# Queries less their maximum: an add by VectorE in place of a TensorE product and a ScalarE copy

## The chip, the cores and the metric

The kernel runs on all 8 cores of one Trainium2 chip, one batch element (512 tokens of 128 features) on each core; the cores do not talk to each other. The metric is the device time of the slowest core in microseconds (us), from launch to the end of its last output transfer. Engines are called PE (TensorE), DVE (VectorE), ACT (ScalarE) and POOL (GpSimd); SP (SyncE) issues the transfers.

## The reference

A macaron block: half a feed-forward step, attention, and half a feed-forward step again, each on a layer norm of the running sum.

```python
x = x + 0.5 * ffn(layernorm(x))      # E=16 experts, top 2, plus one shared expert
x = x + attn(layernorm(x))           # 16 heads of 8 features, causal
x = x + 0.5 * ffn(layernorm(x))
# ffn:  scores = softmax(x @ Wg.T); top 2 weights cw
#       h = u * silu(g) per expert;  z = sum_e cw_e * (h_e @ W2_e);  plus the shared expert
# attn: q, k rotated (xpos); scores = q.k / sqrt(128), causal mask, softmax, times v, then Wo
```

Shapes are x (8, 512, 128), sixteen experts with 64 hidden features and a shared one with 128, all in float32.

## The kernel before, in words

**Tiling.** A core's 512 tokens are two halves `h` of 256. Each feed-forward step is run on each half, which gives four runs `n` (0 and 1 before attention, 2 and 3 behind it). A run has 9 chunks of 128 hidden features in 5 units `u`: `gate_up` and `other_up` (L351: a float32 product as three products of rounded parts), `gate` (ACT, silu), `products` (DVE), `spread_weights` (PE, L342: routing weights spread over the hidden features), `weighted` (POOL, L852, or DVE, L1314) and `ffn_down` (PE, L383).

**Attention.** Queries and keys are rotated by DVE (L1339, L1340), the two terms are added (`add_rotated`, L1353), split into a rounded high part (`high`, ACT) and a low part (`low`, L1357), and laid out by `select` (PE, L434, L438) as strips of 32 rows, four heads to a group `g`, four groups a half. `stack` copies them to `stacked[h][g]` (columns 0 to 255 queries, 256 to 511 keys). Each strip holds three times eight rows of q and two rows in which the queries have zeros and the keys ones. For every group, the kernel first multiplies queries and keys (`max_products`, L459, with the mask added at L469) and DVE takes the maximum of each query (`maxima`, L1377, L1378 for half 0, L1380 for half 1). POOL splits this negative maximum into two bfloat16 parts (`maxima_parts`, L871, L873), and `less_maximum` turns them into the two spare rows. Then the same product is made again with these rows in place (`scores`, L508), now less the maximum, and ACT takes the exponential (`exps`, L1067). POOL clears what lies above the diagonal (`keep`, L860), `values` (L570) multiplies with the values, `outputs` copies, `turn` (L580) transposes, `normalise` divides. Half 1 looks at the keys of both halves (`side` 0 and 1).

**less_maximum before.** Three products into one PSUM bank: an identity product (L488) that copies the query rows of `stacked`, and two (L491) that transpose the maxima's parts and add them. ACT copies the result to `q_less` (`less_copy`, L1060).

```python
mm(bank[:, 0:HALF], rounded[:, 0, :], stacked[h][:, g, 0:HALF], start=True, stop=False, ...)   # L488
last = mm(bank[:, i * P:(i + 1) * P], m_parts[h][:, g, i, :], c["ident_bf"], start=False, ...)  # L491
nc.scalar.copy(q_less[:, g, :], bank_of["less", h, g][:, 0:HALF])                               # L1060
```

**Order.** Each engine has one instruction stream, written out by hand call by call (PE from `keep_warm(11, bank=0)` on, and the lists at the ends of the POOL, ACT and DVE parts). An engine works strictly in that order, and waits on semaphores; PE claims one of 8 PSUM banks with each call and waits until the bank's previous content was read. `fill` (L608) and `keep_warm` (L602) are products on PE whose results nobody reads. SP issues all input transfers at the start, in this order: x of half 0, up weights in pieces with x of half 1 among them, selectors, down weights (`c_downs`), late weights, rotation rows.

## Time and profile before

| | |
|---|---|
| time, three runs | 107.65 us median (107.22 to 113.05) |
| the profiled execution: its own time | 107.95 us |
| its span on the slowest core (core 0) | 106.2 us |
| spans of the other cores | 103.8 to 105.1 us |
| PE busy in the span | 98.0 us (92%), 1226 products |
| DVE, ACT, POOL busy | 75.7, 65.7, 46.1 us |
| the chain that ended last | PE 69%, DMA 12%, DVE 7%, ACT 4%, SP's queue 4% |

The span runs from the first to the last instruction of a core. A matmul's busy time includes its latency, so PE's share is not its fill; the distance from start to start of two products is what one costs in a row. The same holds for DVE and ACT, where an instruction's record is somewhat longer than its distance to the next.

### The profile page before, as it was taken

How to read it: one execution, taken by the hardware profiler on the slowest of the kernel's cores; microseconds unless marked ns; L12 is line 12 of the kernel's file. 1: busy time of each engine (PE TensorE's matmuls, PEld its weight loads, DVE VectorE, ACT ScalarE, POOL GpSimd, SP SyncE). 2: the span in 40 equal slices, each digit the busy share in tenths (PEclk: the TensorE clock that was granted, in tenths of full speed). 3: DMA queues.
4: the chain of work that ended last, by engine and by line, in shares of the span. 5: the costliest groups of instructions: out<-in, count | busy, mean ns of one | idle time of the engine just before them, and what ended most of it. 6: DMA issues, size and time to landing. Idle time of an engine off the chain costs nothing.

```text
span 106.2 us, 3123 instructions; the slowest of 8 cores (103.8 to 106.2 us)
## 1 busy us (share of the span) xinstructions
PE 98.0 (92%) x1226; PEld 79.9 (75%) x1226; DVE 75.7 (71%) x206; ACT 65.7 (62%) x125; POOL 46.1 (43%) x93
## 2 busy tenths in 40 slices
PE   5989973999999999989989999999999999999991
PEld 2367953999999975776757575756785999999990
DVE  5556399554848579999999979788723573776951
ACT  5165961796590271696666895978998932696200
POOL 7514751459799121232723444271458483220000
PEclk9999999999999999999999999999999999999999
DMA  2899998400000000000000000000000000000101
GB/s 66 165 218 280 317 162 182 99 9 0 0 3 6 0 0 6 3 0 6 0 0 6 0 6 0 6 0 3 0 6 0 0 6 0 0 0 0 49 6 49
DMA packets 2558, 4.42 MB, mean 42 GB/s; under 512 B 368, under 2 KB 1520, under 8 KB 2416
## 3 DMA queue, kind: packets, MB, share of 16 engines
q1 hardware_dynamic: 2544, 4.22, 16.9%
q8 instruction: 10, 0.16, 0.7%
q14 instruction: 4, 0.03, 0.1%
HBM read 3.96 MB, written 0.26 MB: 40 GB/s over the span
## 4 chain that ended last, share of the span: by engine, by line
PE 69%; DMA 12%; DVE 7%; ACT 4%; SPq 4%; issue 2%; POOL 0%; POOLq 0%
PE ps L351 19%; PE ps L383 15%; DMA c_downs<-in_downs 12%; PE ps L570 9%; PE ps L459 4%; DVE neg_max L1380 4%; PE ps L508 4%; PE ps L342 3%; PE ps L394 3%; PE ps L608 2%; PE ps L469 2%; PE ps L580 2%; ACT probs_a L1067 1%; PE ps L321 1%; PE ps L311 1%
## 5 line engine op out<-in xcount | busy, mean ns | idle before, releaser
L351 PE MATMUL ps<-xf_parts,up_parts 128*128 128x256 f32 x216 | 30.3, 289 | 0.2 <-POOL up_parts L842 0.2
L351 PEld LDWEIGHTS ps<-xf_parts,up_parts 128*128 128x128 f32 x216 | 27.0, 189 | 0.8 <-POOL up_parts L842 0.7
L383 PE MATMUL ps<-c_downs,hid 128*128 128x128 f32 x144 | 18.1, 275 | 1.8 <-DMA c_downs<-in_downs 1.8
L383 PEld LDWEIGHTS ps<-c_downs,hid 128*128 128x128 f32 x144 | 17.1, 192 | 2.1 <-DVE product L1305 2.0
L1380 DVE TENSOR_REDUCE neg_max<-ps 128x2 f32<-128x768 f32 (+1 forms) x16 | 16.7, 1085 | 1.5 <-PE ps L469 1.3
L852 POOL TENSOR_TENSOR hid<-product,spread 128x512 f32<-128x512 f32 x10 | 12.7, 1284 | 10.3 <-ACT spread L1033 10.0
L1067 ACT ACTIVATE probs_b<-ps 128x1024 f32<-128x1024 f32 (+1 forms) x16 | 14.1, 921 | 2.6 <-PE ps L508 2.5
L1305 DVE TENSOR_TENSOR product<-ps,act 128x512 f32<-128x512 f32 x16 | 10.8, 686 | 3.0 <-PE ps L351 2.7
L1041 ACT ACTIVATE act<-ps 128x512 f32<-128x512 f32 (+1 forms) x20 | 10.6, 561 | 1.7 <-PE ps L351 1.6
L459 PE MATMUL ps<-stacked 32*128 32x256 f32 (+1 forms) x96 | 9.4, 315 | 1.0 <-DVE neg_max L1380 0.3
L508 PE MATMUL ps<-q_less,stacked 32*128 32x256 f32 (+1 forms) x96 | 9.4, 305 | 0.4
L459 PEld LDWEIGHTS ps<-stacked 32*128 32x128 f32 x96 | 6.1, 183 | 3.9 <-issue 3.2
L1033 ACT COPY spread<-ps 128x512 f32<-128x512 f32 x10 | 5.9, 599 | 4.8 <-PE ps L342 4.8
L508 PEld LDWEIGHTS ps<-q_less,stacked 32*128 32x128 f32 x96 | 6.4, 183 | 2.1 <-issue 1.5
L570 PE MATMUL ps<-probs_b,v_aug 128*32 128x256 f32 (+1 forms) x128 | 7.5, 358 | 0.0
L877 POOL TENSOR_TENSOR rstd<-var,minus_half 128x2 f32<-128x2 f32 x6 | 4.2, 705 | 7.4 <-DVE var L1226 7.2
L1067 ACT ACTIVATE probs_a<-ps 128x768 f32<-128x768 f32 x8 | 6.4, 811 | 1.0 <-PE ps L508 0.5
L860 POOL TENSOR_SCALAR_AFFINE_SELECT probs_a<-probs_a 128x512 f32<-128x512 f32 x8 | 4.9, 636 | 4.6 <-ACT probs_a L1067 4.6
L871 POOL CAST m_parts<-neg_max 128x8 bf16<-128x8 f32 x8 | 1.8, 225 | 11.8 <-DVE neg_max L1380 6.0
L860 POOL TENSOR_SCALAR_AFFINE_SELECT probs_b<-probs_b 128x512 f32<-128x512 f32 x8 | 4.9, 636 | 4.3 <-ACT probs_b L1067 4.3
L602 PE MATMUL ps<-probs_a 128*128 128x512 bf16 x15 | 5.5, 520 | 1.2 <-DVE probs_a L1397 1.2
L469 PE MATMUL ps<-eye_bf,mask_t 32*128 32x32 bf16 x256 | 6.3, 174 | 0.0
(116 smaller groups left out, 174.0 us busy)
## 6 DMA issues: line engine op xcount, KB each, us to landing
c_rows<-in_rows SPq DMA_DIRECT2D x1, 1026.0 KB, 16.4
probs_b<-in_w_up SPq DMA_DIRECT2D x4, 256.0 KB, 5.5
c_downs<-in_downs SPq DMA_DIRECT2D x1, 576.0 KB, 12.3
c_late<-in_late SPq DMA_DIRECT2D x1, 512.0 KB, 14.0
c_selectors<-in_selectors SPq DMA_DIRECT2D x1, 320.0 KB, 9.4
x_all<-in_x SPq DMA_DIRECT2D x2, 128.0 KB, 5.0
probs_b<-in_w_up SPq DMA_DIRECT2D x1, 128.0 KB, 3.7
out<-x_all SPq DMA_DIRECT2D x1, 128.0 KB, 1.9
```

What stands on the lines that cost most here:

```text
L351: last = mm(bank[:, i * HALF:(i + 1) * HALF], up_parts[a][:, ch, side, :], xf_parts[n][:, b, :], start=(e == 0), stop=(e == len(UP_TERMS) ...
L383: last = mm(out, hid[:, k % HID_SLOTS, j * HALF + i * P:j * HALF + (i + 1) * P], c["w_down"][:, UNITS[u][j], :], start=first, stop=(u == N ...
L459: mm(two[:, s, col:col + n], stacked[h][rows, g, at * P:(at + 1) * P], stacked[kh][rows, g, HALF:HALF + n], start=(step == 0), stop=False, ...
L469: last = mm(two[:, s, diag + b * ROWS:diag + (b + 1) * ROWS], mask_t[rows, b, :], eye_bf[rows, :], start=False, stop=True, skip_group_chec ...
L508: last = mm(two[:, s, col:col + HALF - q0], stacked[side][rows, g, HALF + j % 2 * P:HALF + (j % 2 + 1) * P], q_less[rows, g, q0:HALF], sta ...
L570: last = mm(bank[32 * hh:32 * hh + 32, q0:HALF], v_aug[kh][:, j % 2, g * GH + hh, :], probs(h, g, kh)[:, hh, col:col + HALF - q0], start=( ...
L852: nc.gpsimd.tensor_tensor(hid[:, k % HID_SLOTS, :], product[:, k % PRODUCT_SLOTS, :], spread[:, place % SPREAD_SLOTS, :], ALU.mult).then_i ...
L860: nc.gpsimd.affine_select(out=blocks, in_=blocks, compare_op=ALU.is_ge, fill=0.0, base=0, pattern=[[0, 4], [1, P]], channel_multiplier=-1) ...
L1041: nc.scalar.activation(act[:, k % ACT_SLOTS, 0:w], bank_of["gate", n, u][:, 0:w], ACT.Silu).then_inc(s_act, 1)
L1067: nc.scalar.activation(probs(h, g, side)[:, 2 * p:2 * p + 2, 0:w], bank_of["scores", h, g, side, p][:, :, 0:w], ACT.Exp).then_inc(s_p[p], 1)
L1305: v.tensor_tensor(out, bank_of["up", n, u][:, 0:w], act[:, k % ACT_SLOTS, 0:w], ALU.mult).then_inc(s_prod, 1)
L1380: v.tensor_reduce(out[:, i], two[:, :, 0:(3 + i) * P], AX.X, ALU.max, negate=True).then_inc(s_max[p], 1)
```

## The change

`less_maximum` keeps only the two products that turn the maxima's parts. A new DVE step `less` adds PSUM's result and the query rows of `stacked` and writes `q_less`. The copy by ACT goes, as does the copy of the identity into `rounded` by POOL.

```diff
@@ PE, less_maximum
-                mm(bank[:, 0:HALF], rounded[:, 0, :], stacked[h][:, g, 0:HALF], start=True, stop=False, skip_group_check=True)
                 wait(s_mp, group(h, g) + 1)
                 for i in range(HT):
-                    last = mm(bank[:, i * P:(i + 1) * P], m_parts[h][:, g, i, :], c["ident_bf"], start=False, stop=True,
-                              skip_group_check=True)
+                    last = mm(bank[:, i * P:(i + 1) * P], m_parts[h][:, g, i, :], c["ident_bf"], start=True, stop=True)
@@ POOL
-                copy(rounded[:, 0, :], ident[:]).then_inc(s_rounded, 1)
+            def add_rotated(h): ...    # the same code as DVE's, called for h=1
+            def low(h): ...            # the same code as DVE's, called for h=1
@@ ACT
-            def less_copy(h, g): ...   # with its 8 calls
@@ DVE
+            def less(h, g):
+                dve.wait_ge(s_stack[h][g], 1)
+                if h:
+                    for p in range(2):
+                        dve.wait_ge(s_sc[p], e_place(0, g, 0) + 1)
+                dve.wait_ge(s_less_ps, group(h, g) + 1)
+                v.tensor_tensor(q_less[:, g, :], bank_of["less", h, g][:, 0:HALF], stacked[h][:, g, 0:HALF].bitcast(F32),
+                                ALU.add).then_inc(s_less, 1)
```

The order of all four streams is written anew. The transfers stay as they are. The parts of it that the prediction speaks of, first on PE ahead of the first `ffn_down`:

```diff
             gate_up(0, 4, bank=2)
-            weights_t(0, bank=3)
-            other_up(0, 4, bank=4)
-            spread_weights(0, 1, bank=3)
-            ffn_down(0, 0, bank=0)
+            turned_mask(bank=3)
+            weights_t(0, bank=5)
+            other_up(0, 4, bank=0)
+            spread_weights(0, 1, bank=6)
+            spread_weights(0, 2, bank=4)
+            spread_weights(0, 3, bank=1)
+            spread_weights(0, 4, bank=5)
+            ffn_down(0, 0, bank=3)
```

PE from the last maximum product on, before and then after:

```diff
-            two_max((1, 3, 0, 1), (1, 3, 1, 1), banks=(6, 2))
-            scores(1, 2, 0, 0, bank=0)
-            values(1, 1, 1)
-            turn(1, 0, bank=5)
-            two_scores((1, 2, 1, 0), (1, 2, 1, 1), banks=(2, 0))
-            values(1, 2, 0, bank=4)
-            less_maximum(1, 3, bank=6)
-            features(4, bank=7)
-            turn(1, 1, bank=5)
-            two_scores((1, 3, 0, 1), (1, 3, 0, 0), banks=(2, 0))
+            max_and_scores((1, 3, 0, 1), (1, 2, 1, 1), banks=(6, 2))
+            scores(1, 2, 0, 0, bank=4)
+            values(1, 1, 1)
+            scores(1, 2, 1, 0, bank=2)
+            features(4, bank=1)
+            less_maximum(1, 3, bank=4)
+            turn(1, 0, bank=5)
+            two_scores((1, 3, 0, 0), (1, 3, 0, 1), banks=(6, 2))
+            values(1, 2, 0, bank=0)
```

DVE from the values of half 0 to the first maximum of half 1 (new order), and POOL over the same stretch:

```
DVE:  norm_stats(3) with_eps(3) values_copy(0) norm_rest(3) maxima(0,0,1) maxima(0,0,0) maxima(0,1,0)
      less(0,0) rotate(1,0) maxima(0,1,1) rotate(1,1) maxima(0,2,1) values_copy(1) less(0,1) maxima(0,2,0)
      maxima(0,3,1) maxima(0,3,0) stack(1,1) stack(1,3) less(0,2) less(0,3) maxima(1,0,1,0) ...
POOL: fill_selections inverse_root(3) maxima_parts(0,0) maxima_parts(0,1) add_rotated(1) keep(0,0,1) low(1)
      keep(0,0,0) keep(0,1,0) maxima_parts(0,2) maxima_parts(0,3) keep(0,1,1) ...
```

At the end of this stretch of DVE the new order is `maxima(1,3,0,0)`, the statistics of norm 4, `less(1,2)`, `maxima(1,3,1,0)`, `maxima(1,3,1,1)`, `norm_rest(4)`, `maxima(1,3,0,1)`, `less(1,3)`; before, `norm_rest(4)` stood behind the last maximum. `strip_identities` (DVE, L1344 and L1346) moves from the very start to between `products(1,2)` and `products(1,3)`, `up_low(0)` ahead of `norm_rest(0)`, and `ones_rows`, `fill_selections`, `zero_values(1)` and `zero_maxima` to other places on POOL. There are 11 fills in attention, as before, at other places.

## Rows read from the trace of the kernel before

**Rows 1.** Spans and granted clocks by core: a core of the other die.

```profile
core 4: 103.8 us, clock 1.000
```

**Rows 2.** Timeline of PE, core 0: start, length, instructions, idle before.

```profile
17.54 0.68 PE L383 MATMUL ps<-c_downs,hid 128*128 128x128 f32 x4 [1.75 <-DMA c_downs<-in_downs]
```

**Rows 3.** Timelines of PE and DVE, core 4.

```profile
15.17 0.61 PE L383 MATMUL ps<-c_downs,hid 128*128 128x128 f32 x4
37.06 0.42 DVE L1377 TENSOR_REDUCE neg_max<-ps 128x2 f32<-128x256 f32 x1 [0.38 <-PE ps L469]
101.49 0.29 DVE L1326 SCALAR_TENSOR_TENSOR x_all<-ps,x_all 128x128 f32<-128x128 f32 x1 [0.15 <-PE ps L383]
```

**Rows 4.** Chain that ended last, core 0, in order of time: start, length, what.

```profile
18.22 0.22 PE ps L342 x2
...
19.77 0.34 PE ps L419 x16
...
57.26 0.28 PE ps L491 x2
...
62.26 0.12 PE ps L488
...
67.00 0.32 PE ps L488
...
72.66 1.00 PE ps L570 x16
...
74.38 0.22 PE ps L580 x2
...
103.93 0.29 DVE x_all L1326
```

**Rows 5.** Busy time by engine in four stretches of attention, core 0: their sum.

```profile
sum 36.20, PE 34.41 PEld 24.37 DVE 33.31 ACT 25.77 POOL 12.96; mean PE 8.60 PEld 6.09 DVE 8.33 ACT 6.44 POOL 3.24
```

**Rows 6.** Groups of instructions: count, busy, mean ns.

```profile
L1250 DVE TENSOR_TENSOR xf_parts<-ps,xf_parts 128x256 fp32r<-128x256 f32 x4 | 1.7, 425 | 3.7 <-ACT xf_parts L1015 3.6
L1060 ACT CAST q_less<-ps 128x256 fp32r<-128x256 f32 x8 | 3.0, 375 | 2.7 <-PE ps L491 2.6
L852 POOL TENSOR_TENSOR hid<-product,spread 128x512 f32<-128x512 f32 x10 | 12.7, 1284 | 10.3 <-ACT spread L1033 10.0 <-DVE product L1305 0.3
```

**Rows 7.** Timeline of DVE in attention, core 0.

```profile
37.11 0.43 DVE L1320 SCALAR_TENSOR_TENSOR x_all<-ps,x_all 128x256 f32<-128x256 f32 x1 [0.59 <-PE ps L383]
38.62 0.42 DVE L1368 TENSOR_TENSOR v_aug<-ps,c_late 128x256 f32<-128x256 f32 x1
38.96 0.16 DVE L1226 TENSOR_SCALAR var<-mv 128x2 f32<-128x2 f32 x1
39.51 0.42 DVE L1377 TENSOR_REDUCE neg_max<-ps 128x2 f32<-128x256 f32 x1 [0.39 <-PE ps L469]
46.23 0.69 DVE L1353 TENSOR_TENSOR rotated<-rot_a,rot_b 128x512 f32<-128x512 f32 x1
52.35 7.05 DVE L1380 TENSOR_REDUCE neg_max<-ps 128x2 f32<-128x768 f32 x7
70.81 2.36 DVE L1380 TENSOR_REDUCE neg_max<-ps 128x2 f32<-128x1024 f32 x2 [0.30 <-PE ps L469]
73.08 0.59 DVE L1235 TENSOR_SCALAR xn<-x_all,mv,rstd 128x128 f32<-128x128 f32 x2
```

**Rows 8.** Timeline of ACT and PE around two of the score products, core 0.

```profile
45.15 1.51 ACT L1067 ACTIVATE probs_a<-ps 128x768 f32<-128x768 f32 x2
...
74.67 0.51 PE L508 MATMUL ps<-q_less,stacked 32*128 32x256 f32 x8
```

**Rows 9.** Timelines of DVE and POOL, core 0: one DVE instruction beside one of POOL.

```profile
27.97 1.05 DVE L1235 TENSOR_SCALAR xn<-x_all,mv,rstd 128x128 f32<-128x128 f32 x2
31.09 1.41 DVE L1305 TENSOR_TENSOR product<-ps,act 128x512 f32<-128x512 f32 x2 [1.47 <-PE ps L351]
27.62 1.06 POOL L894 COPY w_heads<-c_late 128x512 f32<-128x512 f32 x1
```

More of the change, by code:

```diff
@@ L679, in _ @@
[L679 to L683 removed]
+            fill(1, bank=5)
+            two_max((0, 0, 1, 0), (0, 0, 0, 0), banks=(6, 4))
+            max_scores(0, 1, 0, 0, bank=0)
+            features(3, bank=3)
+            fill(1, bank=6)
+            queries(1, bank=6)
+            less_maximum(0, 0, bank=7)
+            max_scores(0, 1, 1, 0, bank=2)
@@ new lines, in _ @@
+            scores(0, 2, 0, 1, bank=0)
+            max_scores(1, 0, 1, 1, bank=6)
+            turn(0, 0, bank=4)
+            values(0, 1, 0, bank=5)
+            max_and_scores((1, 0, 0, 0), (0, 3, 0, 1), banks=(2, 0))
+            max_scores(1, 0, 0, 1, bank=6)
+            fill(1, bank=4)
+            scores(0, 2, 0, 0, bank=4)
+            max_scores(1, 1, 0, 0, bank=0)
+            fill(1, bank=2)
+            fill(1, bank=2)
+            turn(0, 1, bank=2)
+            max_and_scores((1, 1, 1, 0), (0, 3, 0, 0), banks=(4, 6))
@@ new lines, in _ @@
+            less_maximum(1, 0, bank=3)
+            max_scores(1, 1, 0, 1, bank=0)
+            values(0, 2, 0, bank=2)
+            max_and_scores((1, 1, 1, 1), (1, 0, 0, 0), banks=(6, 4))
+            values(0, 3, 0, bank=3)
+            max_scores(1, 2, 1, 0, bank=0)
+            scores(1, 0, 0, 1, bank=4)
+            turn(0, 2, bank=2)
+            fill(1, bank=3)
+            turn(0, 3, bank=3)
+            max_and_scores((1, 2, 0, 0), (1, 0, 1, 1), banks=(6, 0))
+            max_scores(1, 2, 1, 1, bank=4)
@@ new lines, in _ @@
+            turn(1, 3, bank=5)
+            other_up(2, 1, bank=2)
+            weights_t(2, bank=3)
+            heads_t(1, bank=5)
+            gate_up(2, 2, bank=6)
+            spread_weights(2, 1, bank=3)
+            project(1, bank=7)
+            gate_up(2, 3, bank=0)
+            ffn_down(2, 0, bank=1)
+            other_up(2, 2, bank=3)
+            spread_weights(2, 2, bank=4)
+            other_up(2, 3, bank=5)
+            gate_up(2, 4, bank=6)
+            features(5, bank=4)
+            other_up(2, 4, bank=0)
@@ L1053, in stack @@
                 nc.scalar.copy(stacked[h][:, g, :], bank_of["rows", h, g]).then_inc(s_stack[h][g], 1)
-            def less_copy(h, g):
-                sc.wait_ge(s_less_ps, group(h, g) + 1)
-                if h:
-                    for p in range(2):
-                        sc.wait_ge(s_sc[p], e_place(0, g, 0) + 1)
-                nc.scalar.copy(q_less[:, g, :], bank_of["less", h, g][:, 0:HALF]).then_inc(s_less, 1)
             def exps(h, g, side, p):
@@ L1429, in _ @@
             products(1, 2)
+            strip_identities()
             products(1, 3)
```

407 lines of the change are left out of this document (187 added, 220 removed).

## The prediction

> **What bounds the kernel now.** I read the cores first. Core 0 is the slowest with its 106.2 us, core 4 has 103.8 us at full clock [rows 1], so core 0 sets the time, and what it does differently counts. On PE's timeline the first product with the down weights comes at 17.54 us on core 0, behind 1.75 us of idling for their transfer [rows 2]; on core 4 it comes at 15.17 us with no wait listed [rows 3]. The first maximum on DVE is at 39.51 us on core 0 [rows 7] and 37.06 us on core 4, the last add at 103.93 us [rows 4] and 101.49 us [rows 3]: 2.45 us apart there and 2.44 us at the end. So a shift made before attention passes unshortened to the end, and one taken away there will too.
>
> Next the chain of waits. It runs on PE from 17.5 us to the first strips, changes between ACT, PE and DVE in attention, with DVE's maxima last of all; from 57.26 us on it is on PE down to the last add [rows 4]. That says PE bounds from 57 us on. But the stretches of attention show how near the second engine is: in 36.20 us DVE is busy for 33.31 us, ACT for 25.77 and POOL for 12.96 [rows 5]. DVE has 2.9 us of idle time from 37.0 to 73.2 us. PE's 34.41 us there contain 11 fills, whose place something useful or nothing could take. The change puts work on DVE, in just this stretch. Behind it comes some 29 us of feed-forward, in which PE has no gap to speak of: the score products of the last group start at 74.67 us [rows 8], the last add 29.26 us later [rows 4].
>
> **The sum, against the profiled execution** (107.95 us, its span 106.2 us, 1.75 us around it; the median of the runs is 0.3 us lower).
>
> *A. Ahead of the down weights: -1.0 us.* The idle 1.75 us [rows 2] is to hold three more spreads, 0.22 us each, and the turned mask, 0.34 us [rows 4]: 3 x 0.22 + 0.34 = 1.0 us less to do behind 17.54 us. The mask needs the selectors, as the transposed weights behind it did before. The transfers stay as they are, so the end of the wait does too. Bounds: nothing (the banks or the routing weights come late), and the whole gap, 1.75 us. It is worth something on core 0 and little on core 4, which is well ahead.
>
> *B. From `residual(1)` to the end of the last maximum: +0.05 us.* Before: 37.11 to 70.81 + 2.36 = 73.17 us, 36.06 us [rows 7]. DVE's `less` is not in the trace; the nearest row has the same form, a 256-wide PSUM operand with an SBUF one, written as fp32r: 425 ns [rows 6]. From start to start such an add costs 0.34 us (38.62 to 38.96) [rows 7]. Seven of the eight stand ahead of the last maximum: 7 x 0.34 = 2.4 us; at full length they would be 3.0 us. `norm_rest(4)` comes in ahead too: 0.59 us recorded, less the 0.08 us by which the add's record exceeds its distance, 0.5 us. Out go `add_rotated(1)`, 0.69 us recorded, so 0.6 us [rows 7], and `low(1)`, which I take at the same, as its shape is the same. Net: 2.4 + 0.5 - 1.2 = +1.7 us of DVE work, so some 33.3 + 1.7 = 35.0 us [rows 5].
>
> What remains of 2.9 us idle? I followed the new lists of DVE, POOL, PE and ACT against each other from 36.1 us on, with these durations. DVE first waits 0.5 us at `norm_rest(3)` for POOL's root, now asked ahead of any maximum. `less(0,0)` is ready as soon as the third maximum ends, about 41.8 us. POOL's chain for half 1 follows: `add_rotated(1)` and `low(1)` take 1.28 us each there, by the 128x512 multiply of POOL [rows 6], for 0.69 on DVE, so their chain is 1.2 us longer; but `rotate(1,1)` ends near 44.6 us, the add is first in POOL's queue, and the strips come at about 49.0 us. Behind `low(1)` two keeps are queued ahead of `maxima_parts(0,2)` and `(0,3)`, and DVE waits for these with `less(0,2)` and `less(0,3)`, so the first maximum of half 1 starts at about 51.2 us, against 52.35 us [rows 7]. From there the list is DVE work end to end; each `less` has at least two maxima between it and the one that it needs, time enough for POOL and PE. PE, freed of the identity products, has more slack than DVE. I leave 1.1 us idle, the 0.5 of the root and some 0.6 around the strips: 35.0 + 1.1 = 36.1 us. Bounds: 0 left (-1.1 us), and the 2.9 us of before (+1.8 us).
>
> *C. The products and the copy that go: 0.* An identity product takes 0.12 to 0.32 us of the chain [rows 4]; 8 of them, 1.0 to 2.6 us; I take the middle, 1.8. In the stretch where DVE has no gap, PE waits for it, and this becomes waiting. ACT's 8 copies, 3.0 us [rows 6], leave an engine with 10 us idle there [rows 5]. The price of the path from the last maximum to the score products is kept as well: before 73.17 to 74.67 us, 1.5 us [rows 7, 8], with ACT's 375 ns copy in it; now with DVE's 425 ns add [rows 6] in its place. If the cover goes (PE bound after all), the 1.8 us are a gain, the first rival.
>
> *D. The tail: +1.2 us.* In the new list `values(1,2,0)` and `turn(1,1)` stand behind the last group's score products, before ahead of them. They cost 1.00 and 0.22 us [rows 4]. PE has this much more to do behind `less(1,3)`, and it has no gap to hide it in: 29.26 + 1.22 = 30.5 us. `features(4)` ahead is as before. Bounds: 0.9 us (if the longer of the two runs without its latency) and 1.5.
>
> *E. Moved without a price.* `up_low(0)` ahead of `norm_rest(0)` makes the first norm some 0.8 us later, hidden by the wait for x of half 1. The constants on POOL move into its idle time. `strip_identities` moves to DVE's stretch near 30 us. There one DVE instruction that copies from SBUF stretched: the pair of `xn` took 1.05 us beside POOL's copy from 27.62 to 28.68 us [rows 9], where the same pair takes 0.59 us elsewhere [rows 7]. So the strip copy may last as long as POOL's multiply beside it, 1.28 us more. It is covered by DVE's 1.47 us wait for PE ahead of `products` [rows 9]; gone that cover, up to 1.3 us would come on top ahead of attention.
>
> The Trainium skill, page SBUF - State Buffer, section Who interferes with whom, gives the rule: GpSimd and VectorE's two-port or two-SBUF-input instructions exclude each other, while a VectorE instruction with one SBUF input at most does not. The stretched `xn` agrees. By the rule `less`, with PSUM as its other input, is not stretched, and the sum stays; were it stretched by a whole POOL instruction each time, the sum would be up to 7 x 1.28 = 9 us higher.
>
> Sum: -1.0 + 0.05 + 0 + 1.2 = +0.25 us. Profiled time 108.2 us; median 107.65 + 0.25 = 107.9 us.
>
> **Rivals.**
> 1. *PE bounds attention and the work taken off it counts.* For it: the chain is on PE from 57.26 us. Against it: DVE's 35.0 us of work, which stop the 1.8 us of C from counting in full: B with no idle time is -1.1 us in place of +0.05, and the sum is -1.0 - 1.1 + 1.2 = -0.9 us, 106.75 us. Chance 0.22. With D hidden as well it is -2.1 us or more, 105.5 us; that needs gaps in the tail that the trace has not: 0.08.
> 2. *POOL's queue takes the place of what was removed, and the kernel is slower.* If the first exponentials of half 0 come as late as before (45.15 us [rows 8]), POOL waits for them in `keep(0,0,1)`, ahead of `low(1)`: its keep ends at 46.6 or later, and every later part of half 1 follows. `low(1)` then ends at 48.8 us, the strips come at 50.8, and behind `low(1)`, two keeps and the parts of the maxima DVE starts half 1 at 52.8 us, 1.6 us later than in B. Sum +1.85 us, 109.5 us; with POOL's later parts delaying one more `less`, 0.4 us more, 109.9 us. It decides if `low(1)` starts behind 47.5 us. For it: POOL takes 1.28 us where DVE takes 0.69. Against it: `less(0,0)` is ready two us ahead of the copy of before. Chance 0.2, of it half above 2%.
> 3. *The gap ahead of the down weights is not filled*, since `spread_weights(0,3)` and `(0,4)` wait for banks: A is 0 and the sum +1.25 us, 108.9 us. Chance 0.1.
>
> **Numbers.** My forecast, 107.9 us, has the remaining 0.4. The range reaches from 106.4 us (below rival 1 by some 0.4 us, as the lowest run is below the median) to 109.6 us (rival 2), and leaves out the 0.08 below and 0.1 above. About 2% (2.15 us) is what a measurement of this kernel can tell from no change: faster 0.08, slower 0.1, the rest, 0.82, within.
>
> **What would show it.** A: PE's wait for the down weights under 0.9 us on core 0, and `select(0)` near 36.1 us. B: DVE over 95% busy in attention, each add near 425 ns, the last maximum's end near 72.2 us, maxima of half 1 from 51.2 us. C: PE's gaps in attention grow. D: from the last group's score products to the last add 30.5 us. Rival 2: `low(1)` on POOL behind 47.5 us. Wrong would be a last maximum before 71 us or a tail under 29.5 us.

## The result, and the profile after

The changed kernel takes 119.46 us (119.16 to 120.17, four executions). The kernel before took 107.22 and 107.65 us beside it, and 113.05 and 117.68 us in two further executions; such disturbed executions are left out of every ratio below. The ratio is 1.117, 95% interval 1.109 to 1.125. I had forecast 107.9 us, 106.4 to 109.6, "same", and given "slower" 0.1. The sum said +0.25 us; the measured difference is +11.8 us.

The views are read in the order of the prediction. First the cores of the profiled execution (span, mean granted clock):

```profile
core 0: 116.0 us, clock 0.834
core 1: 116.6 us, clock 0.834
core 2: 106.5 us, clock 1.000
core 3: 105.3 us, clock 1.000
core 4: 116.2 us, clock 0.837
core 5: 116.5 us, clock 0.828
core 6: 106.4 us, clock 1.000
core 7: 106.9 us, clock 1.000
```

Two kinds of core run the same program: at the full clock in 105.3 to 106.9 us, at a mean of 0.83 in some 116.3 us. The slow ones come in pairs, 0 with 1 and 4 with 5. In the other three executions 8, 4 and 6 cores were slow, always in such pairs. Core 0 before had 1.000 throughout. So there are two results to explain: about 10 us of clock on some cores, and some 2 us on the others.

The busy time of the engines in stretches of core 1 shows when the clock changed. A row has the stretch and its length, the busy time (and instructions) of PE, PEld (TensorE's weight loads), DVE, ACT and POOL, and then the granted clock, the DMA share and GB/s:

```profile
8.00:10.00 2.00, 1.78 (x15) 1.81 (x16) 1.43 (x6) 1.77 (x7) 1.82 (x4) 1.00 0.94 286
10.00:12.00 2.00, 2.00 (x19) 2.00 (x18) 1.21 (x8) 1.98 (x5) 2.00 (x2) 1.00 1.00 329
12.00:13.00 1.00, 1.00 (x11) 1.00 (x10) 0.72 (x5) 0.99 (x4) 0.62 (x1) 1.00 1.05 348
13.00:14.00 1.00, 1.00 (x10) 1.00 (x9) 0.93 (x7) 0.41 (x1) 0.00 (x0) 0.87 1.09 290
14.00:16.00 2.00, 2.00 (x30) 1.74 (x29) 1.97 (x7) 1.10 (x3) 0.70 (x1) 0.81 1.12 187
...
72.00:115.00 43.00, 41.63 (x411) 36.12 (x403) 23.60 (x76) 24.72 (x47) 13.42 (x22) 0.81 0.02 4
```

The granted clock is 1.00 up to 13 us and 0.81 from 14 us to the end. It falls neither in attention, where the change of the computation is, nor behind a gap of PE: PE has been fully busy since 10 us. PE's timeline on core 1 (start, length, instructions, idle before) shows with what:

```profile
6.88 1.03 PE L600 MATMUL ps<-probs_a 128*128 128x512 bf16 x4
8.22 0.59 PE L321 MATMUL ps<-c_first,xf 128*128 128x16 f32 x4 [0.31 <-ACT xf L1025]
8.66 6.18 PE L351 MATMUL ps<-xf_parts,up_parts 128*128 128x256 f32 x48
14.77 0.45 PE L419 MATMUL ps<-c_selectors 128*32 128x128 bf16 x16
```

and the same stretch of core 0 of the kernel before:

```profile
7.16 1.01 PE L351 MATMUL ps<-xf_parts,up_parts 128*128 128x256 f32 x6
8.01 0.60 PE L602 MATMUL ps<-probs_a 128*128 128x512 bf16 x2
8.78 5.30 PE L351 MATMUL ps<-xf_parts,up_parts 128*128 128x256 f32 x42 [0.16 <-POOL up_parts L842]
```

The 48 float32 products of the first up weights now follow on each other without a break. That alone doesn't decide it for a core: in this execution all eight cores have the unbroken run, and four of them kept the clock, core 3 among them:

```profile
7.33 6.08 PE L351 MATMUL ps<-xf_parts,up_parts 128*128 128x256 f32 x48
```

Before, two `keep_warm` (products of zeros, L602, in the changed kernel L600; their rows carry the tile's name `probs_a`) stood behind the sixth. The new list has all four of them ahead of the logits. That move is part of the change, but neither the parts of the order shown above nor the prediction name it.

**The 2 us on the cores at full clock.** Core 3's windows, from `residual(1)` to the first maximum, to the first maximum of half 1, to the end of the last maximum, and from the last group's score products to the last add:

```profile
33.92:36.96 3.04, 2.78 (x69) 2.25 (x69) 2.27 (x9) 1.56 (x3) 0.69 (x1) 1.00 0.00 0
36.96:49.58 12.62, 11.32 (x212) 8.13 (x210) 12.26 (x28) 7.26 (x11) 5.97 (x13) 1.00 0.01 3
49.58:71.01 21.43, 20.36 (x379) 14.27 (x381) 20.59 (x36) 14.17 (x20) 8.34 (x17) 1.00 0.01 3
72.69:103.03 30.34, 30.21 (x302) 27.65 (x302) 17.55 (x64) 17.65 (x37) 10.64 (x17) 1.00 0.02 6
```

From `residual(1)` to the end of the last maximum it is 71.01 - 33.92 = 37.09 us, where it was 36.06 [rows 7]: +1.03. From there to the score products it is 72.69 - 71.01 = 1.68, where it was 1.50 [rows 7, 8]: +0.18. The tail takes 30.34 us for 29.26 [rows 4]: +1.08. Together +2.3 us.

The same three stretches on core 1 at 0.81 take 39.2, 1.7 and 34.7 us, and its `residual(1)` comes 4.8 us later than core 3's (38.71 to 33.92). Of this 1.3 us were there at the first up product (8.66 to 7.33), ahead of the fall. Core 1 ends 11.4 us behind core 3: 4.8 + 2.2 + 0 + 4.4, of which some 10 us belong to the clock. So the clock costs most where PE bounds, in the two feed-forward steps, and little in attention, where DVE does.

### The profile page after: what moved, and what is told of

Its sections match the earlier page's. It is cut to its first block, busy times and chain, and to the rows that moved or that the text cites. A ratio compares the mean times of both kernels' runs of the same rounds, so it can differ in the third digit from the quotient of the medians.

```text
span 116.5 us, 3110 instructions; the slowest of 8 cores (105.3 to 116.6 us)
## 1 busy us (share of the span) xinstructions
PE 110.9 (95%) x1218; PEld 91.1 (78%) x1218; DVE 76.9 (66%) x212; ACT 63.5 (55%) x117; POOL 49.0 (42%) x94
## 4 chain that ended last, share of the span: by engine, by line
PE 86%; DVE 4%; DMA 3%; issue 1%; SPq 1%; ACT 1%; POOL 1%; DVEq 0%
PE ps L351 25%; PE ps L383 17%; PE ps L568 10%; PE ps L459 7%; PE ps L506 5%; PE ps L394 4%; PE ps L342 4%; DMA probs_b<-in_w_up 3%; PE ps L469 2%; PE ps L606 2%; PE ps L578 2%; PE ps L321 2%; PE ps L490 1%; DVE q_less L1390 1%; PE ps L592 1%
## 5 line engine op out<-in xcount | busy, mean ns | idle before, releaser
L351 PE MATMUL ps<-xf_parts,up_parts 128*128 128x256 f32 x216 | 33.7, 308 | 0.0
L351 PEld LDWEIGHTS ps<-xf_parts,up_parts 128*128 128x128 f32 x216 | 30.0, 212 | 0.4 <-issue 0.2
L383 PE MATMUL ps<-c_downs,hid 128*128 128x128 f32 x144 | 21.5, 309 | 0.0
L383 PEld LDWEIGHTS ps<-c_downs,hid 128*128 128x128 f32 x144 | 20.4, 223 | 0.5 <-issue 0.3
L459 PE MATMUL ps<-stacked 32*128 32x256 f32 (+1 forms) x96 | 12.0, 348 | 0.3 <-DVE q_less L1390 0.3
L506 PE MATMUL ps<-q_less,stacked 32*128 32x256 f32 (+1 forms) x96 | 11.0, 333 | 0.6 <-DVE q_less L1390 0.5
L459 PEld LDWEIGHTS ps<-stacked 32*128 32x128 f32 x96 | 8.1, 215 | 3.9 <-issue 2.5
L506 PEld LDWEIGHTS ps<-q_less,stacked 32*128 32x128 f32 x96 | 7.6, 211 | 2.6 <-issue 2.3
L568 PE MATMUL ps<-probs_b,v_aug 128*32 128x256 f32 (+1 forms) x128 | 8.6, 407 | 0.0
L1316 DVE TENSOR_TENSOR hid<-product,ps 128x512 f32<-128x512 f32 x6 | 4.0, 681 | 3.6 <-PE ps L342 3.5
```

Of the source, the lines that this page charges most:

```text
L351: last = mm(bank[:, i * HALF:(i + 1) * HALF], up_parts[a][:, ch, side, :], xf_parts[n][:, b, :], start=(e == 0), stop=(e == len(UP_TERMS) ...
L383: last = mm(out, hid[:, k % HID_SLOTS, j * HALF + i * P:j * HALF + (i + 1) * P], c["w_down"][:, UNITS[u][j], :], start=first, stop=(u == N ...
L459: mm(two[:, s, col:col + n], stacked[h][rows, g, at * P:(at + 1) * P], stacked[kh][rows, g, HALF:HALF + n], start=(step == 0), stop=False, ...
L506: last = mm(two[:, s, col:col + HALF - q0], stacked[side][rows, g, HALF + j % 2 * P:HALF + (j % 2 + 1) * P], q_less[rows, g, q0:HALF], sta ...
L568: last = mm(bank[32 * hh:32 * hh + 32, q0:HALF], v_aug[kh][:, j % 2, g * GH + hh, :], probs(h, g, kh)[:, hh, col:col + HALF - q0], start=( ...
```

## The experiments

Two theories stood at the start. **Clock theory:** the new first part makes the clock fall, whatever attention does, because the products of zeros no longer break the run. **Attention theory:** the new attention (less work on PE, more on DVE and POOL) costs it. A third asked whether the filled gap ahead of the down weights (part A) was to blame, since it makes PE denser too. A "fall to 0.81" is a core whose mean clock is 0.78 to 0.84. The kernel before, run 52 times beside these experiments, is the measure for all counts of falls below: one of its executions had such a fall (116.32 us, cores 6 and 7 at 0.83).

### Which half of the change: old_first and new_first

old_first is the changed kernel, with the part ahead of attention in all four lists (PE's up to `ffn_down(1, 4)`) as before. new_first is the reverse: the kernel before with its `less_maximum`, ACT's copy and its attention, and the new part ahead. On PE the edit of new_first begins like this; old_first has it the other way round:

```diff
             features(0, bank=0)
             keep_warm(1, bank=1)
             keep_warm(1, bank=1)
+            keep_warm(1, bank=1)
+            keep_warm(1, bank=1)
             logits(0, bank=1)
             gate_up(0, 0, bank=2)
             other_up(0, 0, bank=0)
-            keep_warm(1, bank=3)
-            keep_warm(1, bank=3)
             gate_up(0, 1, bank=3)
```

> The changed kernel with the four streams of the kernel before up to ffn_down(1,4) (PE), low(0) (DVE), inverse_root(3) (POOL) and high(0) (ACT): only attention and what follows are new. Theory 1 (the new, denser order of the first feed-forward steps makes the clock fall to 0.81 and stay): the clock is near 1.0 on all cores, as before, and the time is what the sum gives without its part A, 108 to 109.5 us. Theory 2 (the new attention, with more work side by side, holds the clock down): the clock is near 0.83 on some cores, 117 us or more.

> The kernel before with the four streams of the changed kernel in that first part, and old attention with its identity products and copies by ACT. Theory 1: clock 0.81 on half the cores or more from about 14 us on, 117 to 120 us. Theory 2: clock near 1.0 (a fall of a few us at most), 106.5 to 107.5 us, the 1.0 us of part A less than before.

old_first: 109.81 us, ratio 1.022 (1.017 to 1.028), no core at 0.81. new_first: 106.2 us in one execution, 117.9 to 121.6 us in the other four, with 2, 6, 8 and 8 cores fallen. So the fall is made by the first part alone, and the 2 us by attention and tail alone. One execution of new_first out of five had no fall, with the same unbroken run (48 products from 8.69 us on its core 0). So the program sets how often the fall comes, and not whether it comes in a given execution.

### Undoing one move: warm_back, gap_open, warm_data

warm_back edits the changed kernel so:

```diff
             keep_warm(1, bank=1)
             keep_warm(1, bank=1)
-            keep_warm(1, bank=1)
-            keep_warm(1, bank=1)
             logits(0, bank=1)
             gate_up(0, 0, bank=2)
             other_up(0, 0, bank=0)
+            keep_warm(1, bank=3)
+            keep_warm(1, bank=3)
             gate_up(0, 1, bank=3)
```

gap_open leaves these where they are and moves the mask and three spreads behind the first product with the down weights:

```diff
-            turned_mask(bank=3)
             weights_t(0, bank=5)
             other_up(0, 4, bank=0)
             spread_weights(0, 1, bank=6)
-            spread_weights(0, 2, bank=4)
-            spread_weights(0, 3, bank=1)
-            spread_weights(0, 4, bank=5)
             ffn_down(0, 0, bank=3)
+            spread_weights(0, 2, bank=4)
+            spread_weights(0, 3, bank=1)
+            spread_weights(0, 4, bank=5)
+            turned_mask(bank=7)
```

warm_data is warm_back, with four products of up weights and features, 256 wide, in place of its two products of zeros, 512 wide; nobody reads either:

```diff
-            keep_warm(1, bank=3)
-            keep_warm(1, bank=3)
+            real(4, bank=3)      # mm(bank[:, 0:HALF], up_parts[0][:, 0, 1, :], xf_parts[0][:, 0, :], ...)
```

> The changed kernel with two of the four keep_warm products ahead of logits(0) put back between other_up(0,0) and gate_up(0,1), as before. If the unbroken row of float32 products from 8.7 us on is what counts, these two products of zeros break it: fewer cores at 0.81, under 112 us. If not, 119 us as the changed kernel.

> The changed kernel with turned_mask and spread_weights(0,2) to (0,4) put back behind ffn_down(0,0), so that PE idles again for the down weights from 15.6 to about 17 us. If filling this gap is what keeps the clock down (before, cores 2 and 3 fell to 0.81 at 15 us and came back at 19 us), the clock comes back: a mean clock above 0.95 and under 112 us. If the denser row ahead of 15 us is enough by itself, 119 us.

> The changed kernel with two keep_warm ahead of logits(0), and in the place where the other two stood before, between other_up(0,0) and gate_up(0,1), four products of the same length together on real data (the first up weights and features; result unread). If what matters is that the multiplying of real data is interrupted there, the clock falls and stays at 0.81, 117 to 120 us. If only fewer products of zeros ahead of logits(0) or a later start of gate_up(0,1) matters, clock 1.0 and 110 us as with the zeros in this place.

warm_back: 110.11 us, ratio 1.028 (1.023 to 1.033), no fall in 4 executions. The two products of zeros, moved by some 1.5 us, are worth 9 us. gap_open: 121.05 us, ratio 1.128 (1.123 to 1.133), and all 6 executions fell. Its PE timeline, core 3, has the gap of before back:

```profile
16.98 0.82 PE L383 MATMUL ps<-c_downs,hid 128*128 128x128 f32 x4 [1.47 <-DMA c_downs<-in_downs]
```

but the clock had fallen ahead of it (0.93 from 13 to 14 us, 0.81 then). So here a gap behind the dense run didn't bring it back. What does is open: in the profile of the kernel before cores 2 and 3 fell to 0.81 at 15 us and were back at 1.00 by 20 us, core 3 with PE busy all the while. warm_data: 118.73 us, all 6 executions fell, and this with as much unread work in the same place. PE's timeline of core 6:

```profile
8.39 1.01 PE L351 MATMUL ps<-xf_parts,up_parts 128*128 128x256 f32 x6
9.24 0.64 PE L606 MATMUL ps<-xf_parts,up_parts 128*128 128x256 f32 x4
9.71 5.36 PE L351 MATMUL ps<-xf_parts,up_parts 128*128 128x256 f32 x42
```

Beside warm_back's, core 2, at full clock:

```profile
7.81 1.01 PE L351 MATMUL ps<-xf_parts,up_parts 128*128 128x256 f32 x6
8.66 0.61 PE L600 MATMUL ps<-probs_a 128*128 128x512 bf16 x2
8.92 5.38 PE L351 MATMUL ps<-xf_parts,up_parts 128*128 128x256 f32 x42
```

The break is about as long in both (0.61 and 0.64 us recorded), and PE waits for nothing in either. So it isn't the place or the fewer zeros ahead of the logits that keep the clock up; it is what stands in the break. The break on real data also differs in its type, float32 for bf16, and in its shape, so that it is the zeros as such is the likely reading and not shown: no run has zeros in float32 or real data in bf16 there.

The Trainium skill bears on this, page TensorE: Matmul & The Clock Gate, part The HAM clock gate, with its note on a peak-current limiter: a whole die goes to 13/16 of the clock once three of its cores run dense matmuls, the limiter depends on the data, all-zero operands don't trip it, and it lasts as long as the load. The granted 0.81 agrees with that note (13/16 is 0.8125), and the result of warm_data fits it. In one point the runs say otherwise: the clock fell on pairs of cores, with the other pair of the same die at 1.000 for the whole span (cores 2 and 3 above). The measurement decides here.

### A pause does it too, at an early place: warm_moved, up_late, both_moves, three_moves

warm_moved is the kernel before with nothing but its two `keep_warm` moved ahead of the logits, as new_first's diff shows. up_late is the changed kernel, all four `keep_warm` ahead, with two steps of other engines put back:

```diff
@@ ACT
             up_high(0)
-            up_high(1)
             feature_copy(0)
             feature_high(0)
+            up_high(1)
@@ DVE
-            up_low(0)
             norm_rest(0)
+            up_low(0)
```

both_moves is warm_moved, and ACT's `up_high(1)` moved the other way, to behind `up_high(0)`. three_moves is both_moves, and on DVE:

```diff
             route_top(0)
+            up_low(2)
             route_keys(0)
-            up_low(2)
             route_inverse(0)
```

> The kernel before with one edit: the two keep_warm products between other_up(0,0) and gate_up(0,1) stand ahead of logits(0). Theory (the products of zeros between the first float32 products decide whether the clock falls and stays): clock 0.81 from 14 to 16 us on in most executions, 113 to 121 us. Rival (the new orders of DVE, ACT and POOL in the first part are needed as well): a clock near 1.0 and 107 us, as before.

> The changed kernel, all four keep_warm ahead of logits(0), but with ACT's up_high(1) behind feature_high(0) and DVE's norm_rest(0) ahead of up_low(0), as before: POOL's low part of the second unit then comes later and PE should wait some 0.6 us for it between other_up(0,0) and gate_up(0,1), where the products of zeros stood. If any pause in the products on real data keeps the clock up: clock 1.0 in most executions, 109 to 111 us. If zeros are needed and a wait does not do: 0.81 as in the changed kernel, 119 us.

> The kernel before, with two moves alone: the two products of zeros from among the float32 products to ahead of the logits, and ACT's rounding of the second up weights (up_high(1)) ahead of the first feature copy, so that POOL's part is there in time. Theory (the fall to 0.81 of the granted clock needs only an unbroken run of these products): PE has no wait left between the first 6 and the next 42, and on some of the cores the clock falls to 0.81 by 13 to 15 us and stays: 116 to 121 us as in new_first. Rival (something else of the new order is needed too): the clock stays, 107 to 108 us.

> both_moves, and DVE splits the third piece of the up weights (up_low(2)) ahead of the routing keys, as in the changed kernel. In both_moves PE idled 0.41 us for it between the 12th and the 13th of the float32 products. Theory (an unbroken run of the float32 products makes the clock fall, whatever stands behind it): no wait is left among the 48, and in a part of the executions pairs of cores fall to 0.81, 116 to 121 us. Rival (something else of the new order is needed): no core falls to 0.81, 107 to 108 us.

warm_moved: ratio 0.998 (0.990 to 1.006), no fall to 0.81 in 10 executions. My expectation of a fall failed: with the zeros gone PE waits there for POOL's part of the up weights. Its timeline, core 3 (the view ends inside the run of 42), and then that of up_late, core 2:

```profile
7.38 0.96 PE L351 MATMUL ps<-xf_parts,up_parts 128*128 128x256 f32 x6
8.93 3.26 PE L351 MATMUL ps<-xf_parts,up_parts 128*128 128x256 f32 x25 [0.59 <-POOL up_parts L842]
```

```profile
7.57 0.96 PE L351 MATMUL ps<-xf_parts,up_parts 128*128 128x256 f32 x6
9.10 5.37 PE L351 MATMUL ps<-xf_parts,up_parts 128*128 128x256 f32 x42 [0.58 <-POOL up_parts L847]
```

up_late, the changed kernel with its four zeros ahead but that wait restored: 109.97 us, ratio 1.025 (1.012 to 1.037), no fall in 4. A pause of 0.58 us does what the two products of zeros do (0.61 us recorded). So harmless-looking moves had to come together: the zeros away, and the up weights earlier, which took away the wait that would have stood in for them. Which of up_late's two steps matters isn't separated.

Then I tried to make the kernel before fall by these moves alone. It didn't come to an unbroken run: each move uncovered the next wait, and the falls expected of both runs stayed away. both_moves (ratio 1.003, 0.995 to 1.010; no fall to 0.81 in 12) and three_moves (107.25 to 113.01 us, no ratio; none in 5) still have a pause behind the 12th product, core 4 of the first and core 0 of the second (that view ends inside the run of 36):

```profile
10.23 4.58 PE L351 MATMUL ps<-xf_parts,up_parts 128*128 128x256 f32 x36 [0.41 <-DVE top_keys L1280]
```

```profile
11.06 4.22 PE L351 MATMUL ps<-xf_parts,up_parts 128*128 128x256 f32 x33 [0.89 <-DVE top_keys L1280]
```

With a pause at the 12th the old list doesn't fall. That it would fall without one isn't shown: the only runs of old attention with an unbroken run are new_first's, and they have the whole new first part.

### How long, and where: one_zero, zeros_later, low_late

All three edit the changed kernel. one_zero is warm_back with one `keep_warm` moved in place of two. zeros_later moves two, but to another place; low_late leaves PE's list and puts DVE's `up_low(2)` behind `route_keys(0)`, as it stood before:

```diff
             other_up(0, 2, bank=1)
+            keep_warm(1, bank=6)
+            keep_warm(1, bank=6)
             gate_up(0, 3, bank=6)
```

> The changed kernel with one product of zeros put back between the 6th and 7th float32 products, three left ahead of the logits. If one is enough: 110 us, clock 1.0. If the break has to be as long as in warm_back (2) or up_late (0.58 us idle): the clock falls to 0.81 on pairs of cores, 118 to 120 us. A mix over the executions would say that the kernel stands near the edge.

> The changed kernel with the two products of zeros put between the 18th and the 19th of the float32 products, in place of between the 6th and the 7th. Theory A (what counts is that the run is broken anywhere ahead of 13 us): clock 1.0, 110 us as warm_back. Theory B (what counts is the start of the run, as by a slow rise in its first products): the clock falls, 118 to 120 us.

> The changed kernel with nothing but DVE's up_low(2) put behind the routing keys, where it stood before. PE should then idle some 0.4 us between the 12th and the 13th float32 product. Theory (a break early in the run is enough, whatever makes it): clock 1.0, 109 to 110.5 us. Rival (the break of up_late and warm_back works only between the 6th and the 7th): the clock falls, 118 to 120 us.

By the timeline the break of zeros_later came behind the 30th product, at 12 us, not the 18th as I had counted, and that of low_late behind the 18th, 0.75 to 1.38 us long, and not the 0.4 us behind the 12th that I had expected. Executions with a fall: one_zero 2 of 5 (108.6 to 110.0 us without, 119.6 with), low_late 2 of 4 (109.6 and 120.0 us), zeros_later 4 of 6 (111.7 to 120.4 us); the changed kernel 4 of 4. So with a short early break or a long late one the fall comes in some executions and not in others; the counts are too small to rank the three. Nor are two zeros behind the 6th a guarantee: first_and_warm, below, fell in 1 of 10, norm_later in 2 of 9.

### Part A alone: first_and_warm

This is new_first, with warm_back's diff on it.

> The new order of the first part with old attention, and the two products of zeros back ahead of gate_up(0,1). Theory: the clock stays at 1.0 in nearly all executions; part A is then alone: between no gain and 1.0 us, 106.3 to 107.4 us. Rival: the filled gap ahead of the down weights alone still brings the clock down in some executions.

Ratio 1.003 (0.998 to 1.009). The new first part, with its clock mended, is worth nothing; the forecast gave it 1.0 us. Its profile has both sides of that, here core 4, which is at full clock:

```profile
16.96 0.61 PE L383 MATMUL ps<-c_downs,hid 128*128 128x128 f32 x4
35.34 0.42 DVE L1320 SCALAR_TENSOR_TENSOR x_all<-ps,x_all 128x256 f32<-128x256 f32 x1
```

From the first product with the down weights to `residual(1)` it is 18.38 us. Core 4 of the kernel before has the product at 15.17 us [rows 3] and `residual(1)` at 34.67, 19.50 us apart: the work that moved ahead is gone from behind. But the first product comes 1.8 us later than there.

### The add alone, in the old order: less_only, less_heat, less_fill

less_only is the kernel before with the change of `less_maximum` alone: the identity product and ACT's copy out, DVE's `less` in, at the places where the list of before leaves room, and `add_rotated(1)` and `low(1)` still on DVE (three of the eight calls are shown):

```diff
@@ DVE
+            less(0, 0)
             rotate(1, 0)
...
+            less(0, 2)
             normalise(0, 0)
+            less(0, 3)
```

less_heat issues the identity product again, and what it writes is overwritten by the two that follow; less_fill has ten fills in place of it:

```diff
@@ less_heat, less_maximum
+                mm(bank[:, 0:HALF], rounded[:, 0, :], stacked[h][:, g, 0:HALF], start=True, stop=True)
@@ less_fill, PE
+            fill(4, bank=0)
             select(1, banks=(0, 1, 2, 3))
...
+            fill(3, bank=4)
             max_scores(1, 0, 0, 0, bank=4)
...
+            fill(3, bank=0)
             two_max((1, 0, 0, 1), (1, 0, 1, 1), banks=(0, 4))
```

> The kernel before in its own order: identity products and ACT copies out, less on DVE at the places where the copies were ready; add_rotated(1) and low(1) stay on DVE. Clock 1.0. If DVE bounds attention, 7 adds of 0.34 us in its row: up to 2.4 us slower, 108.5 to 109.7 us. If PE bounds it, the identity products' 0.12 to 0.32 us each come back: 106 to 107 us.

> less_only with the identity products put back ahead of the turned parts, which then overwrite them (start=True), so that they do nothing but keep PE at work; the add by DVE stays. Theory (less_only is slow since PE stands still too much from 48 us on and its clock falls to 0.5): the clock comes back towards 1.0, and what is left is the price of the adds in DVE's row, 108.5 to 109.7 us. Rival (the adds themselves and what they hold up cost the 9 us, the clock is a consequence that stays): 114 us or more and a clock under 0.97.

> less_only with ten more products that nobody reads (4 ahead of the selections of half 1, 3 and 3 ahead of the first maxima of half 1), where PE waits for DVE 0.73, 0.64 and 0.64 us. Theory (in the old order DVE's adds open gaps on PE there, and the clock falls to 0.5 behind them): the clock stays at 1.0 or falls less often, 108 to 110 us, the adds' own cost of some 2.5 us left. Rival (the 0.5 has another cause): 114 to 117 us, clocks of 0.91 to 0.97 as before, and the fills' 1 to 2 us on top.

less_only: 117.11 us, ratio 1.092 (1.078 to 1.105), where I had expected 108.5 to 109.7 at a clock of 1.0. This is another fall, and not to 0.81. In windows of core 3:

```profile
48.00:50.00 2.00, 1.52 (x25) 1.10 (x25) 1.87 (x5) 1.01 (x3) 0.61 (x3) 1.00 0.00 0
...
52.00:54.00 2.00, 1.36 (x33) 1.02 (x37) 1.98 (x3) 1.18 (x2) 0.63 (x1) 1.00 0.00 0
...
56.00:60.00 4.00, 2.95 (x44) 1.64 (x42) 3.27 (x6) 1.16 (x3) 2.10 (x5) 0.76 0.00 0
```

Around the start of half 1 DVE has next to no idle time, and PE waits for it: 0.73 us ahead of the selections, 0.64 and 0.65 us for maxima. Behind that the clock is 0.5 for some us (the lower of PE's two levels, 1.2 of 2.4 GHz); core 7 has it from 54 to 74 us:

```profile
52.00:56.00 4.00, 3.22 (x57) 2.15 (x61) 3.98 (x5) 1.62 (x2) 0.79 (x2) 0.73 0.00 0
56.00:60.00 4.00, 3.81 (x64) 2.85 (x56) 3.17 (x5) 1.72 (x3) 1.01 (x3) 0.50 0.02 4
...
68.00:72.00 4.00, 4.00 (x48) 2.00 (x46) 2.80 (x3) 1.48 (x3) 1.22 (x2) 0.50 0.00 0
```

All 40 core spans of less_only have a mean clock under 0.99, for 19 of 152 of the kernel before beside it. Put work on PE and it becomes rarer: 29 of 32 with the identity products (less_heat, 114.0 us, no ratio), 18 of 32 with the ten fills (less_fill, 114.39 us, ratio 1.053, 1.022 to 1.084). Both times lie where the rival expectations had them, at 114 us or more. So the counts lean towards my theory that PE's gaps cause the fall, and neither run shows it; other gaps remain, and on one core of less_fill the clock was at 0.5 from 60 to 66 us. What the adds cost without any fall can be read on the cores at full clock: a median span of 107.2 us on 14 such cores of less_fill, against 104.3 us on 96 of the kernel before beside it. So the change of `less_maximum` without a new order costs up to 2.9 us, part of it the ten fills. less_heat has only two such cores: 106.7 us, 2.3 above the kernel before beside it (104.4). With the new order it is 106.5 us (27 cores of warm_back, the kernel before 104.2 there), 2.3 us again. So at full clock the new order saves little or nothing; but in attention it keeps the clock up, with 3 of 32 spans of warm_back under 0.99.

### Parts B and D on their own: norm_later, tail_back

Both edit warm_back, whose clock holds. norm_later puts `norm_rest(3)` behind the first maximum, as before; tail_back puts `values(1, 2, 0)` back ahead of the last group, and changes the order of two exponentials that it would otherwise wait for:

```diff
@@ norm_later, DVE
-            norm_rest(3)
             maxima(0, 0, 1, 0)
+            norm_rest(3)
@@ tail_back, PE (turn(1, 0) and features(4) change banks)
+            values(1, 2, 0, bank=1)
-            less_maximum(1, 3, bank=4)
+            less_maximum(1, 3, bank=3)
...
-            values(1, 2, 0, bank=0)
@@ tail_back, ACT
-            exps(1, 2, 1, 1)
             exps(1, 2, 0, 0)
+            exps(1, 2, 1, 1)
```

> warm_back with DVE's norm_rest(3) behind maxima(0,0,1,0), as before behind the first maximum: DVE no longer waits for POOL's root ahead of its first maximum. 0.3 to 0.5 us less than warm_back if DVE's row sets the end of attention; nothing if PE does.

> warm_back (110.1 us) with values(1,2,0) ahead of less_maximum(1,3), for which ACT takes exps(1,2,0,0) one place earlier and three banks are exchanged. Part D of the sum says that 1.0 us of PE's work leaves the row behind the last maximum; up to 0.5 us of it may come back as a later less(1,3). So 0.5 to 1.0 us less than warm_back, 109.1 to 109.6 us. If the tail had room for it, no change, 110.1 us.

norm_later: 119.66 us, no ratio; 50 of its 72 core spans have a mean clock under 0.99. On core 0, at full clock, the first maximum came 2.41 us behind `select(0)` where that of warm_back's core 2 came 2.92, as expected; but the first maximum of half 1 came 13.48 us later, for 12.62. PE's timeline of that core has the reason:

```profile
39.49 0.41 PE L311 MATMUL ps<-ident,xn 128*128 128x128 f32 x2 [0.75 <-DVE xn L1237]
```

PE now waits 0.75 us for the norm; and on core 3 the clock is at 0.62 on average in the next 4 us. The gain of 0.5 us that I had expected is there, and 0.86 us is lost behind it. So the 0.6 us at `norm_rest(3)` were the smaller of two prices, and can't be had back by this swap.

tail_back: 115.38 us, no ratio; the cores at full clock 108.9 us in the median, against 106.5. I had expected a gain of 0.5 to 1.0 us, and it lost 2.4. PE's timeline of core 2:

```profile
72.65 0.44 PE L506 MATMUL ps<-q_less,stacked 32*128 32x256 f32 x4 [1.03 <-ACT probs_b L1077]
...
73.39 1.07 PE L568 MATMUL ps<-probs_b,v_aug 128*32 128x256 f32 x16
74.39 0.29 PE L490 MATMUL ps<-c_selectors,m_parts 128*128 128x128 bf16 x2
...
75.39 0.51 PE L506 MATMUL ps<-q_less,stacked 32*128 32x256 f32 x8 [0.48 <-DVE q_less L1390]
```

With the banks and exponentials of this list PE waits 1.03 us for an exponential ahead of the score products, and `less_maximum(1,3)` stands at 74.39 us, for 72.57 in warm_back. So D's move was bought for something: it let the last group's maximum through. I had priced only what it cost. The tail didn't get shorter either: from the last group's score products to the last add it is 30.67 us (75.39 to 106.06), for 30.35 on core 2 of warm_back, with waits of 0.41 and 0.64 us for ACT in it.

No version here beats both kernels; the nearest to the kernel before are its own variants with a ratio of 1.00.

## Why the prediction was wrong, point by point

**The step that failed** is *E. Moved without a price*. It lists what moves at no cost, `up_low(0)` among it, and the two `keep_warm` and ACT's `up_high(1)` are not even in it. I took unread products on zeros to be filler, which is harmless wherever it stands, and no step of the sum asked what the granted clock would do. It was 1.00 in all of the rows I read, and I let it stay so. Worth some 9 us on the slowest core: 119.46 us for the changed kernel against 110.11 with the two put back. It is more than every other term of the sum together. The runs show which moves of the program bring the fall; what the chip responds to is not shown.

**A (-1.0 us): 0,** by first_and_warm's 1.003. The work was sized right: from the first down product to `residual(1)` it is 18.38 to 18.46 us on the cores of first_and_warm, and 19.5 to 20.1 before. What failed is its cover. The 1.75 us of idling [rows 2] stood on core 0 of one execution; cores 5 and 2 had 0.66 and 0.45 us, and the other five no wait at all. On those the work put ahead only makes the first down product later. I used core 4 [rows 3] to show that core 0 sets the time, and not to see that the gap comes and goes. The second part is in E: `up_low(0)` ahead of `norm_rest(0)` was to be hidden by the wait for x. In the medians of the eight cores the first up product starts at 7.30 us before and at 8.38 in first_and_warm; in up_late, which undoes this step and `up_high(1)`, at 7.37. So it wasn't hidden. Each of these is one profile.

**B (+0.05 us): +1.03.** Of its two terms the work was right: 2.27 + 12.26 + 20.59 = 35.1 us of DVE in the rows of core 3, forecast 35.0. `less` takes 421 ns in the mean, forecast 425:

```profile
L1390 DVE TENSOR_TENSOR q_less<-ps,stacked 128x256 fp32r<-128x256 f32 x8 | 3.3, 421 | 1.4 <-PE ps L490 1.3
```

so it isn't stretched beside POOL: one at 44.48 us on core 3 took 0.41 us while POOL's clearing ran from 44.36 to 45.00 us. That agrees with the Trainium skill, page SBUF - State Buffer, section Who interferes with whom, by which a VectorE instruction with one SBUF input at most isn't held up by GpSimd. The mis-sized term is the idle time left: 2.0 us, not 1.1. Ahead of the first maximum it is 0.77 us, half of it the wait that I had named, for POOL's root:

```profile
36.44 0.60 DVE L1237 TENSOR_SCALAR xn<-x_all,mv,rstd 128x128 f32<-128x128 f32 x2 [0.37 <-POOL rstd L882]
```

Before, an equal wait stood ahead of the first maximum (0.39 us, for PE) [rows 7]; now `norm_rest(3)` stands in front of it as well, and the first maximum starts 3.04 us behind `residual(1)`, before 39.51 - 37.11 = 2.40 [rows 7]. From there to half 1 it is 12.62 us for 12.84, with 0.36 us idle. The largest part, 0.84 us, is in half 1, where I had let DVE work end to end: 21.43 us to the end of the last maximum, for 73.17 - 52.35 = 20.82 [rows 7], of which DVE worked 18.87. So of 1.7 us of added work there 1.1 went into idle time and 0.6 onto the end.

**C (0): no gain from the products and copies, +0.18 for the path.** PE's idle time from `residual(1)` to the end of the last maximum grew from 1.8 to 2.6 us, as forecast. The wait for the last turned maximum on DVE, core 3, then the add:

```profile
72.16 0.42 DVE L1390 TENSOR_TENSOR q_less<-ps,stacked 128x256 fp32r<-128x256 f32 x1 [1.16 <-PE ps L490]
```

**D (+1.2 us): +1.08,** right in size, and the rows agree with its reason: PE is busy for 30.21 of the tail's 30.34 us, before for 29.16 of 29.26. tail_back, which put one of the two steps back ahead, didn't gain it back.

**Rival 1** (PE bounds) is out: PE's idle time in attention grew, as C said, and B lost. **Rival 2** (POOL's queue) had its decision point, `low(1)` behind 47.5 us, with `residual(1)` at 36.1: 11.4 us later. On core 3 it started at 45.14 us, 11.2 us behind `residual(1)` at 33.92, and took 1.27 us:

```profile
43.14 1.27 POOL L936 TENSOR_TENSOR rotated<-rot_a,rot_b 128x512 f32<-128x512 f32 x1
44.36 0.64 POOL L865 TENSOR_SCALAR_AFFINE_SELECT probs_a<-probs_a 128x512 f32<-128x512 f32 x1
45.14 1.27 POOL L940 TENSOR_TENSOR halves<-rotated,halves 128x512 fp32r<-128x512 f32 x1
```

So it missed its point by 0.2 us only, and its mechanism didn't happen: the clearing at 44.36 us follows on the add without a wait for an exponential. What was late was the add, behind `maxima_parts(0,1)` and DVE's second `rotate`, which ended at 43.06 us, 9.1 us behind `residual(1)` for 8.5 in the forecast. DVE starts half 1 15.7 us behind `residual(1)`; B had 15.1, rival 2 16.7. The result is "slower", as it said, for another reason. **Rival 3** (the gap not filled, 108.9 us) was right in its price of A, 0, for another reason than it gave.

With A at 0, B at 1.03, C at 0.18 and D at 1.08 the sum is +2.3 us, 109.9 us: what warm_back (110.11), up_late (109.97) and old_first (109.81) measure. The range would have missed that narrowly; the clock put the result 10 us out of it.

## What to carry to other kernels

Before costing any rewritten order, list what breaks up PE's densest run of products on real data (the moves that mattered here), filler on zeros and short waits for a late operand alike, and treat the removal of the last such break as a risk of a lower clock on the whole rest of the kernel, to be given its own chance. Filler is not free to move, and making an operand earlier is not free of risk either. A gap that is long on one core of one execution and absent on five others was worth nothing here; a term needs it on most cores.

## What the runs showed of the hardware that I had not expected

- A granted clock of 0.81 on cores in pairs (0 with 1, 2 with 3, and so on), the others of the chip at 1.000 beside them, with the same program and the same unbroken run; from 13 to 15 us on, and in the changed kernel to the end of the span.
- What the runs say of its cause, in executions with a fall: no break, 14 of 15 (the changed kernel, gap_open, new_first); real data as the break, 6 of 6; two products of zeros behind the 6th, 3 of 27 (warm_back, tail_back, first_and_warm, norm_later), and 1 of 52 in the kernel before, which has them too; a pause behind the 6th or the 12th, 0 of 31, of which up_late's 4 are in the new list and 27 in the old (warm_moved, both_moves, three_moves). Open is what tells the executions of one program apart, why four cores of eight fall, and why the clock didn't come back in attention, where PE had gaps.
- DVE's add of a PSUM and an SBUF operand, 256 wide, took 421 ns and wasn't longer beside POOL; the 512-wide adds of POOL took 1.27 us where DVE took 0.69 [rows 7].
- The price of 0.81 was uneven: 2.2 us in 37 of attention (DVE bounds), 4.4 us in 30 of feed-forward (PE bounds).
